# The scale product of the fp4 quantiser of an adaLN block, issued on GpSimd instead of VectorE

### What is the reference?

```python
def fp4_quant_dequant(x):                  # blocks of 16 along the last dim
    scale = maximum(max(abs(xb), -1) / 6.0, 1e-12)
    xn = xb / scale
    idx = searchsorted(_MID, abs(xn))      # grid 0, .5, 1, 1.5, 2, 3, 4, 6
    return _GRID[idx] * sign(xn) * scale

def fp4_linear(x, w):
    return einsum('bsk,nk->bsn', fp4_quant_dequant(x), fp4_quant_dequant(w))

# x: (4, 4096, 1024); attention: 16 heads of 64; ffn width 2816
h = layernorm(x) * (1 + ca) + sa
x = x + ga * attention(h)
h = layernorm(x) * (1 + cb) + sb
h2 = silu(fp4_linear(h, w_gate)) * fp4_linear(h, w_up)
return x + gb * fp4_linear(h2, w_down)
```

### Which lines change?

The last of the three instructions of the rounding, the product with the scales, leaves VectorE's program. GpSimd runs one tensor_tensor product per piece, after a semaphore from VectorE (s_rd), and signals the quantised piece itself. The sign that the product carried (a factor of -1) moves into the instruction ahead of it, whose form changes from an addition to a subtraction. A rounding counts two steps in the plan instead of three. Before the first step of a later scaling or normalising that uses the same set of buffers, VectorE waits until GpSimd has finished the product that reads them.

```diff
@@
-        size = {"n": 2, "f": 5, "b": 3}
+        size = {"n": 2, "f": 5, "b": 2}
@@
+    NTH = [sum(p[0] == PIECES[i][0] for p in PIECES[:i]) for i in range(len(PIECES))]
+    FREES = {}
+    for at, (kind, i) in enumerate(ORDER):
+        old = [j for k, j in ORDER[:at] if k == "b" and j % 2 == i % 2]
+        if kind != "b" and old:
+            FREES[kind, i] = old[-1]
@@ prog_gpsimd, after barrier(e, 2)
+        for i, (kind, k, n, w, c0, m) in enumerate(PIECES):
+            e.wait_ge(s_rd, i + 1)
+            e.tensor_tensor(place(i)[0], qt[i % 2][:, 0:n * w].rearrange("p (c n) -> p c n", c=n),
+                            qs_[i % 2][:, None, 0:w].broadcast_to([P, n, w]), ALU.mult).then_inc((s_h2q if kind == "x" else s_hq), 1)
@@ normalise(k)
+            buffers_free(("n", k))
@@
+        def buffers_free(item):
+
+            if item in FREES:
+                i = FREES[item]
+                e.wait_ge(s_h2q if PIECES[i][0] == "x" else s_hq, NTH[i] + 1)
@@ scales(i)
             b = i % 2
+            buffers_free(("f", i))
@@ rounding(i)
             e.wait_ge(s_qa, i + 1)
-            e.scalar_tensor_tensor(t, a, 4194724.0, t, ALU.max, ALU.add)
-            e.drain()
-            yield
             e.scalar_tensor_tensor(t, a, 4194724.0, t, ALU.max, ALU.subtract)
             e.drain()
             yield
-            e.scalar_tensor_tensor(src, t.rearrange("p (c n) -> p c n", c=n), -1.0,
-                                   qs_[b][:, None, 0:w].broadcast_to([P, n, w]),
-                                   ALU.mult, ALU.mult).then_inc((s_h2q if kind == "x" else s_hq), 1)
+            e.scalar_tensor_tensor(t, a, 4194724.0, t, ALU.max, ALU.subtract).then_inc(s_rd, 1)
             yield
```

More of the change, by code:

```diff
@@ L212, in build @@
     d_wg, d_wd = sems("d_wg", 2), sems("d_wd", 4)
-    s_qt, s_qa = sem("s_qt"), sem("s_qa")
+    s_qt, s_qa, s_rd = sem("s_qt"), sem("s_qa"), sem("s_rd")
     s_gu, s_si, s_mu, s_hq = (sem(n) for n in ("s_gu", "s_si", "s_mu", "s_hq"))
@@ L328, in plan, with place @@
         return pieces, order, count, mods, mags
-    PIECES, ORDER, COUNT, MOD_AT, MAG_AT = plan()
+    def place(i):
+        kind, k, n, w, c0, m = PIECES[i]
+        if kind == "x":
+            return h2q[:, :, w * k:w * (k + 1)], h2q_i[:, :, w // 2 * k:w // 2 * (k + 1)]
+        return (hq[k % 2][:, c0:c0 + n, w * m:w * (m + 1)],
+                hq_i[k % 2][:, c0:c0 + n, w // 2 * m:w // 2 * (m + 1)])
+    PIECES, ORDER, COUNT, MOD_AT, MAG_AT = plan()
+    NTH = [sum(p[0] == PIECES[i][0] for p in PIECES[:i]) for i in range(len(PIECES))]
[4 more added lines that the diff above has]
+            FREES[kind, i] = old[-1]
     def prog_sync(e):
```

### What did one profiled run look like?

How to read it: one execution, slowest core, us unless ns; L and a number is a source line. 1 busy time by engine, 2 the same in 40 slices (tenths; PEclk the granted TensorE clock), 3 DMA queues, 4 the chain that set the end, 5 groups by cost and what they waited for, 6 DMA issues and landing times.

```text
span 2506.0 us, 28065 instructions; the slowest of 8 cores (2489.9 to 2506.0 us)
## 1 busy us (share of the span) xinstructions
PE 1864.6 (74%) x8252; PEld 724.2 (29%) x8400; DVE 1674.3 (67%) x1814; ACT 1386.7 (55%) x1472; POOL 59.7 (2%) x80
## 2 busy tenths in 40 slices
PE   1677678687787778778786876878667777787777
PEld 0233222232232223223232322223223233233323
DVE  4565357657576676656766676744858888889883
ACT  5344378688687778778687885995531111111110
POOL 1000000000000000000000000000000000000000
PEclk9898899899899999999898998998879898889989
DMA  9799963221221221122201213501112224233223
GB/s 270 113 100 75 48 188 118 61 51 52 60 66 36 53 68 53 35 67 60 68 27 51 69 43 68 168 10 34 34 67 102 100 105 130 101 107 128 101 84 126
DMA packets 119230, 206.62 MB, mean 82 GB/s; under 512 B 67344, under 2 KB 67600, under 8 KB 115504
## 3 DMA queue, kind: packets, MB, share of 16 engines
q1 hardware_dynamic: 88640, 140.86, 24.3%
q0 software_dynamic: 30160, 59.77, 9.5%
q10 hardware_dynamic: 288, 4.19, 0.5%
HBM read 178.72 MB, written 34.47 MB: 85 GB/s over the span
## 4 chain that ended last, share of the span: by engine, by line
DVE 30%; PE 23%; DVEq 13%; ACT 12%; issue 10%; DMA 10%; SPq 1%; ACTq 0%; POOL 0%; another core or an unknown queue 0%; POOLq 0%
ACT pb L571 10%; PE pv_ps L1156 5%; PE pv_ps L1158 4%; PE s_ps L1141 4%; DMA vscr<-vst 4%; DVE wqs L648 3%; PE dn_ps L1292 2%; DVEq L961 2%; DVE qt L999 2%; DVEq L997 2%; DVE hq L1016 2%; DMA wd<-wq_dr 2%; PE aux L1089 2%; DMA xs<-x 2%; PE gu_ps L1270 2%
## 5 line engine op out<-in xcount | busy, mean ns | idle before, releaser
L571 ACT ACTIVATE pb<-s_ps,negc 128x1024 bf16<-128x1024 f32 x1024 | 1070.8, 1111 | 324.6 <-PE s_ps L1143 316.8
L1156 PE MATMUL pv_ps<-pb,vb 128*65 128x512 bf16 x1024 | 431.4, 421 | 177.4 <-DVE sst L842 177.4
L1141 PE MATMUL s_ps<-qb,kb 64*128 64x512 bf16 x1024 | 381.3, 387 | 137.7 <-ACT pb L571 122.9
L1158 PE MATMUL pv_ps<-pb,vb 128*65 128x512 bf16 x1024 | 418.2, 408 | 0.0
L1143 PE MATMUL s_ps<-qb,kb 64*128 64x512 bf16 x1024 | 388.3, 393 | 0.0
L1270 PE MATMUL pj_ps<-h2q,wgu 128*128 128x512 bf16 x690 | 190.8, 435 | 77.7 <-DVE hq L1016 76.1
L1156 PEld LDWEIGHTS pv_ps<-pb,vb 128*65 128x65 bf16 x1024 | 120.1, 117 | 376.4 <-issue 329.6
L610 ACT ACTIVATE qa<-qt 128x2048 bf16<-128x2048 f32 (+1 forms) x32 | 57.7, 1803 | 306.3 <-DVE qt L984 306.3
L1089 PE MATMUL aux<-h,wqk 128*128 128x512 bf16 x681 | 209.0, 388 | 20.2 <-DVE nall L740 11.8
L1141 PEld LDWEIGHTS s_ps<-qb,kb 64*128 64x128 bf16 x1024 | 90.4, 93 | 441.9 <-issue 438.8
L1292 PE MATMUL dn_ps<-hq,wd 128*128 128x512 bf16 x690 | 167.2, 401 | 47.3 <-DMA wd<-wq_dr 46.8
(11 more groups left out here) (135 smaller groups left out, 2213.8 us busy)
## 6 DMA issues: line engine op xcount, KB each, us to landing
wgu<-wq_dr SPq DMA_DIRECT2D x44, 1024.0 KB, 5.9
wd<-wq_dr SPq DMA_DIRECT2D x41, 512.0 KB, 5.3
xs<-x SPq DMA_DIRECT2D x8, 2048.0 KB, 26.5
wtile<-wmod POOLq DMA_DIRECT2D x16, 1024.0 KB, 6.1
wq_dr<-wout SPq DMA_DIRECT2D x32, 512.0 KB, 3.0
wtile<-wgate POOLq DMA_DIRECT2D x11, 1024.0 KB, 8.3
wtile<-wup POOLq DMA_DIRECT2D x11, 1024.0 KB, 7.8
wtile<-wdown POOLq DMA_DIRECT2D x10, 1024.0 KB, 9.2
```

The lines of the kernel that those rows point to most:

```text
L571: e.activation(pbuf[G % NPB][:], s_ps[G % 2][:], AF.Exp, bias=negc[pp % 2][:], scale=0.125).then_inc(s_E, 1)
L1141: e.matmul(s_ps[G % 2][:, 0:512], kb[u][0:64, P * kt:P * (kt + 1)], qb[u][0:64, QS * qs:QS * (qs + 1)], start=True, stop=True, tile_positi ...
L1156: e.matmul(pv_ps[:, 0:512], vb[pp % 2][:, kt, 0:65], pbuf[G % NPB][:, 0:512], start=(kt == 0), stop=(kt == KT - 1))
L1158: e.matmul(pv_ps[:, 512:1024], vb[pp % 2][:, kt, 65:130], pbuf[G % NPB][:, 512:1024], start=(kt == 0), stop=(kt == KT - 1)).then_inc(s_PV, 1)
```

### How fast was the old version?

| | |
|---|---|
| time, median of 3 runs | 2508.88 us (2508.29 to 2553.7) |
| profiled execution: its own time, span of its slowest core | 2507.61 us, 2506.0 us |
| TensorE busy | 1864.6 us (74%) |
| VectorE busy | 1674.3 us (67%) |
| ScalarE busy | 1386.7 us (55%) |
| GpSimd busy | 59.7 us (2%) |

### Faster or slower?

Change in run time: +2.5%.

| | before | after |
|---|---|---|
| time, median | 2508.59 us | 2568.87 us |
| span of the slowest core, profiled execution | 2506.0 us | 2566.7 us |
| VectorE busy | 1674.3 us | 1625.8 us |
| GpSimd busy | 59.7 us | 195.2 us |

The ratio is 1.0246, 95% interval 1.0226 to 1.0266: slower, by about 60 us. VectorE's busy time fell by 48.5 us and the kernel still became slower.

A forecast was written before the change was run, and what follows sets the result against it. VectorE was taken to set the feed-forward pace. Some 147 us of exposed GpSimd product against 69 gone gave +78; about 10 and 25 back, some 8 added: about +51 us. Predicted 2560 us, range 2525 to 2600.

The forecast's parts named there:

- The products taken off VectorE: Feed-forward roundings: 32 products leave VectorE, 45.7 + 18.3 + 4.9 = 69 us, all on its path.
- The product on GpSimd: Each rounding's product on GpSimd: 4.6 us likeliest, twice VectorE's pace, plus 0.3 us of hops; some 147 us in all.
- That the product is exposed: VectorE's next scaling waits for GpSimd over shared buffers; only 0.69 us multiplies slip in, about 10 us back.
- The silu waits: VectorE waiting for silus behind ScalarE's step: about 25 of 65.4 us come back with seven steps to a piece.
- The shifted slots: Quantiser steps shifted among the plan's slots: some 8 us added.

### Why was the prediction right in its outcome, and where its terms were off?

**The main cause.** The change replaced 69 us of products on VectorE by 135.5 us of products on GpSimd, which for the most part do not run beside VectorE's work but instead of it: 123 us of them came back on VectorE as waits (104.0 us) and stretched instructions (19.0 us). Most of it is not a matter of buffers: VectorE's instructions with their inputs in SBUF stood still beside the product when the wait was put later (stretched by 102 us, ratio 1.0196). The time rose from 2508.6 to 2568.9 us, a ratio of 1.0246. About three quarters of that come with GpSimd's product, and a quarter with the plan, which now counts seven steps to a piece: with the product on GpSimd and eight steps the ratio was 1.0183, and with seven steps and the product on VectorE it was 1.0090. A kernel in which GpSimd made only half of each product took 1.0021 of the time before: 56 us came back for 65 us of GpSimd's work.

**The products taken off VectorE: right.** The forecast counted 69 us. All 32 are gone from VectorE.

**The product on GpSimd: right in size.** The forecast had no row for it and took twice VectorE's time, 4.6 us, as the likeliest between once and three times, with 0.3 us for the two semaphores; from the rows alone that was a guess, and it held. Measured were 4.505 us (VectorE's product took 2.285) and 0.13 + 0.11 = 0.24 us. The Trainium skill, GPSIMD Engine Reference, section "Elementwise — side-by-side cycle accounting", gives 4497 ns for an addition of this length; the trace agrees to 0.2%.

**That the product is exposed: right, but for half of the reason.** The forecast said that VectorE would wait because the next scaling uses the same buffers. It does: 24 waits, 104.0 us, and 19 us more in stretched instructions. But the buffers alone are not what makes the product costly. With the wait put three steps later, so that VectorE could run on, the waits vanished and the time was still 1.0196 of before: VectorE's instructions were stretched by 102 us instead. An AND of 0.69 us took 4.44 us, and it ended 0.56 us after GpSimd's product. Instructions with one input in PSUM ran through beside it, the multiply at 0.69 us. The Trainium skill, SBUF — State Buffer, section "Who interferes with whom", says that a VectorE instruction with two inputs in SBUF, or in a mode that uses both of its ports on one tensor, contends with a GpSimd instruction that reads SBUF, that the one issued first holds the shared ports for its whole length while the other is blocked, and that a VectorE instruction with at most one SBUF input outside those modes does not contend. The trace agrees: the stretched maxima and roundings have two SBUF inputs, and the multiply, at 0.69 us, has one; an AND issued 0.05 us ahead of the product kept its 0.69 us, and the product took 5.01 us. That the AND, with one SBUF input, was in such a mode is inferred and not shown by a run: its pace (1024 elements in 685 ns, where a product of 1024 took 1220) fits it, but the maximum, with two inputs, keeps that pace too (687 ns).

**The silu waits: wrong.** The forecast counted about 25 us back, because with seven steps to a piece half of the silus would fall behind a rounding step. The waits went from 77.8 to 75.8 us. The gain is there in the stages up to the third up stage (47.3 + 17.1 us before, 39.7 + 9.2 after, 15.5 us less), but the last up stage gave it back (13.4 us before, 27.0 after).

**The shifted slots: too small.** A fixed plan hands every slot two or three steps of the quantiser, and the forecast allowed some 8 us, without a reason for the size, for the shift that a shorter rounding makes in it. The plan alone, with the product left on VectorE, cost some 17 us (its ratio, 1.0090, allows 15 to 30); giving the changed kernel its old plan back took off some 16 us (ratio 1.0183 against 1.0246). Counting a rounding as two steps empties the plan's queue early: eight of the 22 slots of the last up stage and three of the eight of the following down stage have no quantiser step. VectorE idles there at TensorE's pace, while the slots before are fuller than they were. The waits for the down matmuls rose from 37.6 to 52.1 us.

**The sum.** From the two traces, each of its slowest core: products -68.9, waits for GpSimd +104.0, stretched instructions +19.0, silu waits -2.0, waits for the down matmuls +14.5, one wait for another core at the end -4.0; together +62.6 us, where the spans differ by 60.7. The forecast came to +51 us because it took the exposed product for some 14 us more than it was (147 less 10 against 104 + 19) and the rest, silus and slots, for some 25 us better than it was (-17 against +8.5). The errors partly cancelled: that the sum came within 10 us of the measured 60 is in part luck.

### What carries over to other kernels?

Before work is moved from a busy VectorE to an idle GpSimd, ask which VectorE instructions will run beside it. Here those with all their inputs in SBUF (maxima and roundings with two, the AND with one) took turns with GpSimd's product, and those with one input in PSUM did not; so a product of 2.29 us was exchanged for one of 4.5 us on the same path. Whether reciprocals and shuffles could run beside it stays open. A wait that the profile shows on a buffer need not be the limit; see in the trace whether an instruction that did overlap was stretched, before another buffer is bought. And where a plan hands out steps by count, taking a step away moves work forward: look at which slots run empty at the end.

### What did the runs show of the hardware that was not expected?

- Blocking goes both ways. With the wait put later, an AND of VectorE that began 0.05 us ahead of GpSimd's product ran its 0.69 us, and the product took 5.01 us instead of 4.50; begun 0.63 us behind it, the AND took 4.44 us.
- A blocked instruction is seen in the profile as busy, not as waiting. With the wait put later VectorE's busy time rose from 1625.8 to 1709.5 us though its instructions are of the same work.
- GpSimd's product with a broadcast second input and a bf16 output scales with its length: 4.505 us for 2048 elements per partition, 2.347 for 1024, 1.266 for 512.
